# Raw FFN weights held in the score stacks' region, weight splits moved ahead of the scores, own k and q high parts made on GpSimd

**Profiler page.** One profiled execution on the slowest core, in us unless ns is written; L12 is line 12 of the kernel. 1 busy time (PEld: TensorE's weight loads), 2 busy tenths in 40 slices (PEclk: granted clock), 3 DMA queues, 4 the chain that ended last, 5 costly groups with the idle time before them and its releaser, 6 DMA issues.

```text
span 215.5 us, 3736 instructions; the slowest of 8 cores (212.2 to 215.5 us)
## 1 busy us (share of the span) xinstructions
PE 183.3 (85%) x1352; PEld 120.0 (56%) x1352; DVE 164.2 (76%) x395; ACT 132.1 (61%) x241; POOL 53.0 (25%) x66
## 2 busy tenths in 40 slices
PE   8928669899999999998779979698679949869992
PEld 8923223375444444775675547447569848626551
DVE  4938669687995289999999979998297845995045
ACT  2689439659597957879468585551997497500000
POOL 3300110079801345764678500000000000000000
PEclk9996996999999999999988999879999988969998
DMA  5999321400435858770531064306000000000004
GB/s 158 178 261 374 97 109 24 170 3 0 151 116 174 202 134 201 186 255 5 177 120 49 0 169 181 140 6 195 3 0 3 3 3 0 3 3 0 3 24 175
DMA packets 8583, 21.84 MB, mean 101 GB/s; under 512 B 1008, under 2 KB 4336, under 8 KB 7408
## 3 DMA queue, kind: packets, MB, share of 16 engines
q1 hardware_dynamic: 8416, 21.50, 33.6%
q10 hardware_dynamic: 144, 0.02, 0.2%
HBM read 17.32 MB, written 1.05 MB: 85 GB/s over the span
## 4 chain that ended last, share of the span: by engine, by line
DVE 44%; PE 26%; ACT 16%; issue 9%; POOL 2%; DMA 2%; DVEq 0%; ACTq 0%; POOLq 0%
PE main L465 6%; DVE kvq_up L1085 6%; PE main L709 5%; PE main L428 4%; PE sc_ps L709 3%; ACT stacks L743 3%; DVE kd_region L1334 3%; DVE ln L1013 2%; DVE low_max L1108 2%; DVE att_h L1326 2%; DVE att_h L1151 2%; ACT kvq_up L743 2%; DVE ln L1014 2%; DVE att_h L1146 2%; DVE gate_region L1085 2%
## 5 line engine op out<-in xcount | busy, mean ns | idle before, releaser
L558 PE MATMUL main<-pre_v,gate_region 128*128 128x256 f16 x88 | 13.7, 279 | 7.0 <-ACT pre_v L726 3.5
L465 PE MATMUL main<-xto_region,kvq_up 128*128 128x512 f16 x84 | 18.4, 379 | 0.0
L1391 POOL TENSOR_TENSOR tmp<-kd_region,tmp 128x512 f16<-128x512 f32 x7 | 10.8, 1545 | 21.8 <-DVE xb L1038 16.1
L726 ACT ACTIVATE att_h<-kd_region 128x256 f16<-128x256 f32 x22 | 9.1, 413 | 9.8 <-DVE kd_region L1334 9.4
L558 PE MATMUL main<-pre_v,kvq_up 128*128 128x256 f16 x88 | 14.3, 289 | 0.0
L558 PE MATMUL sc_ps<-pre_v,gate_region 128*128 128x256 f16 x88 | 14.1, 286 | 0.0
L1085 DVE SCALAR_TENSOR_TENSOR kvq_up<-raw,w_scale,kvq_up 128x1024 f16<-128x1024 f32 (+2 forms) x8 | 12.9, 1629 | 1.4 <-ACT kvq_up L726 1.4
L709 PE MATMUL main<-stacks,att_h 128*128 128x512 f16 x44 | 11.5, 421 | 2.8 <-DVE att_h L1326 2.8
L558 PEld LDWEIGHTS main<-pre_v,gate_region 128*128 128x128 f16 x88 | 8.3, 101 | 9.8 <-issue 7.1
L558 PE MATMUL sc_ps<-pre_v,kvq_up 128*128 128x256 f16 x88 | 13.7, 280 | 0.0
L465 PEld LDWEIGHTS main<-xto_region,kvq_up 128*128 128x128 f16 x84 | 8.2, 98 | 9.5
(11 more groups left out here) (233 smaller groups left out, 466.6 us busy)
## 6 DMA issues: line engine op xcount, KB each, us to landing
raw<-w_gate SPq DMA_DIRECT2D x2, 1024.0 KB, 7.0
raw<-w_up SPq DMA_DIRECT2D x2, 1024.0 KB, 7.9
stacks<-tmp SPq DMA_DIRECT2D x12, 128.0 KB, 2.3
stacks<-gate_region SPq DMA_DIRECT2D x12, 128.0 KB, 2.3
xa<-x_pre SPq DMA_DIRECT2D x2, 512.0 KB, 7.7
raw<-w_v SPq DMA_DIRECT2D x2, 512.0 KB, 13.2
xb<-x_own SPq DMA_DIRECT2D x1, 1024.0 KB, 15.0
raw<-w_q SPq DMA_DIRECT2D x1, 1024.0 KB, 15.4
```

Of the source, the lines that this page charges most:

```text
L465: last = nc.tensor.matmul(ps[:], weight(m, s, c)[:, g * P:(g + 1) * P], a[w][:, c, :], start=(c == 0 and n == 0), stop=(c == DC - 1 and n ...
L558: last = nc.tensor.matmul(ps[:, i * HALF:(i + 1) * HALF], weight(m, w, c)[:, cc * P:(cc + 1) * P], x2t[part][:, cc, tok], start=(part == 0 ...
L726: copy = lambda dst, src, **k: nc.scalar.activation(dst, src, ACT.Copy, **k)
L1391: sub = lambda out_, a, b: nc.gpsimd.tensor_tensor(out_, a, b, ALU.subtract)
```

**Starting point.**

| what | value |
|---|---|
| median of 3 runs (lowest, highest) | 218.16 us (216.63, 219.49) |
| the profiled execution: its time, its span | 217.35 us, 215.5 us |
| spans of the 8 cores, granted clock | 212.2 to 215.5 us, 0.947 to 0.959 |
| busy: PE, DVE, ACT, POOL | 183.3 (85%), 164.2 (76%), 132.1 (61%), 53.0 (25%) us |
| chain that ended last, by engine | DVE 44%, PE 26%, ACT 16%, issue 9% |
| look at a piece of 2048 columns (L1108) | 1.22 us |
| scales chain of gate0 and up0 on VectorE | from 77.10 to 80.42 us |
| load of raw up0 issued | 61.22 us |

**Computes.**

```python
def attention(x):                       # x: normalized, 1024 x 512; 16 heads of 32
    q, k, v, u = split(x @ W_qkvu.T)    # q, k go through SiLU
    for each block:                     # linear attention with decay per head
        o = (q * q_decay) @ kv + ((q @ k.T) * diag_decay) @ v
        kv = block_decay * kv + (k * k_decay).T @ v
    o = o * rsqrt(mean(o * o) + 1e-6)
    return (u * o) @ W_out.T
def ffn(x):                             # INTER = 1408
    g = (x @ gate_w.T) * gate_s
    u = (x @ up_w.T) * up_s
    return ((silu(g) * u) @ down_w.T) * down_s
x = x + attention(layernorm(x))
x = x + ffn(layernorm(x))
```

**Change tried.** Raw `o`, `gate0` and `up0` are loaded into three quarters of `stacks` (`STAGED`), and the other pieces have fixed ring buffers (`IN_RING`) that are waited for by name (`RING_AFTER`). The k stack is built after the low part of `o`, the q stack after the low part of `up0`. The high parts of own k and q are made by GpSimd instead of ScalarE, q's parts lie in `att_h`, and squares, norms, highs, lows and looks of the weights stand earlier in the engines' orders.

```diff
-IN_RING = [("k0", "k1", "k2"), ("v0", "v1")] + [(p[0],) for p in PIECES if p[1] not in "kv" and p[0] not in OWN_RAW]
+IN_RING = {"k0": 0, "k1": 0, "k2": 0, "v0": 1, "v1": 1, "q": 2, "u": 0, "gate1": 1, "up1": 2, "gate2": 0, "down2": 2}
+RING_AFTER = {"u": ("k0", "k1", "k2"), "gate1": ("v0", "v1"), "up1": ("q",), "gate2": ("u",), "down2": ("up1",)}
+STAGED = {"o": 1, "gate0": 2, "up0": 3}
-FFN_LOOKS = {1: ("up1",), 7: ("gate2",), 9: ("up2",), 17: ("down0",)}
+FFN_LOOKS = {7: ("gate2",), 9: ("up2",), 17: ("down0",)}
-        q_parts = parts(gate_region, PIECE, [HG, TOK])
+        q_parts = parts(att_h, 1024, [HG, TOK])
...
# SyncE
-            for piece in ("q", "u", "o", "gate0", "up0"):
+            load("q")
+            wait_raw(sp, PIECE_NO["q"])
+            for piece in ("u", "o", "gate0", "up0", "gate1", "up1", "gate2"):
                 load(piece)
             sp.wait_ge(pe["stp"], 1)
+            sp.wait_ge(*low_done("o"))
             stack(k_parts, k_stack, (0, 1, 0), k_stacked, k_lo)
+            sp.wait_ge(*low_done("up0"))
             stack(q_parts, q_stack, (0, 0, 1), q_stacked, q_lo)
-            load("gate1")
-            load("up1")
...
-            load("gate2")
# TensorE
             prefix_state(3)
+            norms("o")
             feature_major("ko", "k", xto, 1)
...
-            norms("o")
             feature_major("qo", "q", xto, 1)
+            norms("gu0")
             feature_major("qo", "q", xto, 2)
             feature_major("qo", "q", xto, 3)
-            norms("gu0")
...
+            norms("gu1")
             scores(0)
...
                 if c == 2:
-                    norms("gu1")
                     g_transposes(0)
# ScalarE
+            square("gu0", ["gate0"])
             for g in range(HG):
-                silu_own("ko", k_t, k_parts[0], g, SC_K, IK, k_hi)
-                if g == 0:
-                    square("o")
+                silu_own("ko", k_t, g, SC_K)
+                if g == 1:
+                    high("o")
-                if g == 2:
-                    square("gu0", ["gate0"])
+            square("gu0", ["up0"])
             for g in range(HG):
-                silu_own("qo", q_t, q_parts[0], g, SC_Q, IQ, q_hi)
+                silu_own("qo", q_t, g, SC_Q)
                 if g == 1:
-                    square("gu0", ["up0"])
-            high("o")
+                    square("gu1", ["gate1"])
+                if g == 2:
+                    high("gate0")
+            high("up0")
             v_high("vo", v_own, 0, NT)
             act.wait_ge(k_stacked, STACK_DMAS)
             kd_high(NT)
+            square("gu1", ["up1"])
             v_high("vo", v_own, 1, NT + 1)
-            high("gate0")
             kd_high(NT + 1)
             v_high("vo", v_own, 2, NT + 2)
-            high("up0")
...
-            square("gu1", ["gate1"])
+            high("gate1")
# chunk loop on ScalarE: high("up1") after chunk 0, square("gu2", ["gate2"]) after chunk 1;
# squares of up1, gate2 and highs of gate1, up1 leave their places at chunks 0, 2 and 3
# VectorE
             for g in range(HG):
                 kq_low(k_t, k_parts, g, IK, k_hi, k_lo)
-                if g == 2:
+                if g == 0:
                     in_turn(powers("o"))
...
+            low("o")
             for g in range(HG):
                 kq_low(q_t, q_parts, g, IQ, q_hi, q_lo)
-            in_turn(gate_up_scales(0))
+                if g == 1:
+                    in_turn(gate_up_scales(0))
+            low("gate0")
             v_low("vo", v_own, 0, NT)
             kd_own_made(0)
-            low("o")
+            low("up0")
             v_low("vo", v_own, 1, NT + 1)
             kd_own_made(1)
-            low("gate0")
+            look("gate0")
+            look("up0")
             v_low("vo", v_own, 2, NT + 2)
             kd_own_made(2)
+            in_turn(gate_up_scales(1))
             weigh(0, 0)
             weigh(0, 1)
             p_low(0, 0)
-            look("gate0")
             for c in range(1, NT):
...
                 if c == 3:
-                    in_turn(gate_up_scales(1))
...
                 if c == 1:
                     p_low(c, 1)
-                    low("up0")
-                    look("up0")
+                    low("gate1")
+                    look("gate1")
...
-            low("gate1")
-            look("gate1")
+            low("up1")
+            look("up1")
# GpSimd
+            def own_high(kind, src, dst, g, inv_, done):
+                pool.wait_ge(freed[kind], g + 1)
+                nc.gpsimd.tensor_scalar(dst[:, g, :], src[:, g, :], inv_, 1.0, ALU.mult, ALU.mult).then_inc(done, 1)
+            for g in range(HG):
+                own_high("ko", k_t, k_parts[0], g, IK, k_hi)
             pool.wait_ge(q_decay_ready, 1)
             for g in range(HG):
+                own_high("qo", q_t, q_parts[0], g, IQ, q_hi)
                 pool.wait_ge(q_lo, g + 1)
                 mul(q, q, q_decay ...)
```

**Forecast.** The prediction took VectorE to bound the chunk loop and first FFN steps, with the q stack's building at risk: 218.2 + 12 lost before the scores - 8 given back = 222 us, 80% range 215 to 229.

**After the run.** The edit cost 6.3% of the run time.

| | before | changed |
|---|---|---|
| runs | 216.63 to 219.61 us | 231.51 and 232.86 us |
| ratio, 95% interval | | 1.063 (1.048 to 1.078) |
| profiled execution: time, span of the slowest core | 217.35, 215.5 us | 231.51, 229.7 us |
| busy, slowest core: PE, DVE, ACT, POOL | 183.3, 164.2, 132.1, 53.0 us | 187.6, 166.2, 126.5, 61.1 us |
| chain that ended last: DVE, PE, ACT, POOL | 44, 26, 16, 2% | 37, 24, 18, 8% |

The change makes the kernel 6% slower. The engines did the same work, but for the eight highs that went from ScalarE to GpSimd; the time is waiting.

What follows compares the result with a forecast made beforehand.

Steps and rivals of the forecast that it cites:

- The first scores come 9 to 13 us late, say 12: Ahead of the chunk loop: q stack first issued at 86 to 91, first scores at 96 to 100, 12 us lost.
- 19.2 us of work ahead of the stack: VectorE's lows, powers, scales and product after the state's product at 63.04, so the q stack at 82.3 at the earliest.
- The reasons given for that delay: Before the q stack: it waits for up0's low, behind VectorE's work and GpSimd's highs; ScalarE's high of o waits too.
- GpSimd's highs in turn with its decay products: Ahead of the q stack: high some 1.2 us, low 0.75, product 1.26; four rounds about 13 us, weight lows behind them.
- about 8 us come back in the chunk loop and the FFN: Looks, second scales chain, a low and ScalarE work leave these VectorE-bound stages, first weighting starts sooner: worth about 8 us.
- A busy share of 98% in 10 us slices: Chunk loop and first FFN steps: VectorE busy 9.8 of 10 us at 100 and 130, so taken to bound them.

**Why the prediction was wrong.**

The main cause of the 6.3%: splits of FFN and output weights were put ahead of the own tokens' k, q and v steps on ScalarE and VectorE, which keep their order, and the q stack was made to wait for the last of them. With own k, q and v ahead again, the stack's wait for weights lifted, the highs on ScalarE and the later looks and scales back in the chunk loop, but the early loads, the early squares of o, gate0 and gate1 and the early split of o kept, the ratio fell from 1.063 to 1.004 and the first scores from 99.9 to 87.1 us (86.5 before the change). Put back one on top of another, the pieces gave: the stack's wait lifted, 1.063 to 1.046; VectorE's looks, scales and later lows back in the loop, 1.039; the highs on ScalarE, 1.027; own k and q ahead of the weights, 1.02 in one run, so nothing clear; own v ahead of gate0, 1.004. In another order the shares would differ; own v ahead of gate0 was not tried alone.

- **The first scores come 9 to 13 us late, say 12.** Nearly right: 13.4 us in the median of the cores (86.5 to 99.9), with the q stack issued at 90.2, inside the predicted 86 to 91. That VectorE had 19.2 us of work ahead of the stack, with waits on top, was of the right kind.
- **The reasons given for that delay** were right only in part. Lifting the stack's wait for the low of up0 brought 3.7 us of the 13.7 us (1.063 to 1.046), and the scores moved 4.0 us although the stack moved 5.8. A second limit was missed altogether: TensorE's banks wait for the own v lows, which stood behind the low of gate0. With the q stack issued at 77.5 the scores still came at 93.4 (92.5 on a core with a granted clock of 0.953, where the stack was issued at 76.8); moving the v steps ahead of gate0 (and the squares of up1 behind) brought them to 87.1.
- **GpSimd's highs in turn with its decay products were priced at 1.2 us each and about 13 us for four rounds.** Mis-sized, and the total came near by luck: with no other wait in it a high took 0.69 us and a round 2.8 us (75.58 to 78.39 on core 0), 11 for four; but from the first q high to the end of the last q low there it took 13.2 us (71.75 to 84.97), since ScalarE's last q SiLU stood behind a high of gate0 that waited 5.6 us for its scales, which the prediction had not counted. Putting the highs back on ScalarE alone gave 1.061 against 1.063, nothing that the intervals tell apart; with the stack's wait for weights lifted and VectorE's order undone first, it gave 2.6 us.
- **The step that failed: about 8 us come back in the chunk loop and the FFN, because VectorE bounds them.** Next to nothing came back. In the medians of the eight cores the first scores came 13.4 us later and the span is 13.3 us longer (214.1 to 227.5): 0.1 us returned. Core 0 got back 1.5: there the stretch from first scores to first FFN matmul grew by 1.1 us (43.2 to 44.3), the FFN steps shrank by 2.2 (57.7 to 55.5), the rest by 0.4: 14.0 + 1.1 - 2.2 - 0.4 = 12.5, the difference of its spans. VectorE did lose 3.8 us of work in the loop (34.25 to 30.41), but it then idled 6.0 us instead of 1.25. TensorE also began the loop at its lower clock (granted 0.50 from 100.8 to 103.8), behind a wait of 4.1 us: the first 16 score matmuls took 1.86 us instead of 1.05, the 12 behind them 3.52 instead of 2.75.

What it idled for is in the waits that opened in the loop. VectorE of the changed kernel, core 0:

```profile
112.80 1.23 DVE L1147 TENSOR_TENSOR att_h<-att_h 128x1024 f16<-128x1024 f32 x1 [1.98 <-ACT att_h L725]
...
126.83 0.69 DVE L1114 SCALAR_TENSOR_TENSOR tmp<-main,tmp 128x512 f16<-128x512 f32 x1 [1.80 <-ACT tmp L725]
...
135.10 2.54 DVE L1172 SCALAR_TENSOR_TENSOR o_sb<-u_sb,rms,o_sb 128x512 f32<-128x512 f32 x1 [0.83 <-POOL rms L1475]
```

The first is ScalarE's high of the probabilities behind a copy of u whose product TensorE now made late; the second the gated output's high; the third GpSimd's chain of 1-column operations that makes the gate. Before the change, with the looks and the second scales chain in its list, VectorE's longest wait in the loop was 0.5 us; that this work is what hid the others' chains is read from the order of the rows and was not tried by itself. A busy share of 98% in 10 us slices said that VectorE was hardly idle, not that the others ended far ahead of it. By the medians of the cores, the stretch from the first weighting to the end of the FFN steps took 98.9 us before the change and 98.1, 98.9 and 98.5 us in three kernels with this work back in it (the stack's wait for weights lifted; the highs on ScalarE too; own k, q and v ahead too), against 98.1 us in the changed kernel and 97.1 us in the changed kernel with the stack's wait lifted. The pulled-ahead work was worth at most 1.8 us there.

With the delay as measured and 0.1 instead of 8, the sum is 218.2 + 13.4 - 0.1 = 231.5 us, as measured; the range of 215 to 229 ended below. What stays open: how the two limits ahead of the scores share the delay, since they overlap (moving the highs back gave nothing clear alone and 2.6 us behind two other steps), and what the lower clock behind TensorE's waits costs by itself.

**What to carry to other kernels.**

Ask of each weight operation moved ahead not only whether its engine has time there, but which data-path operation stands behind it in that engine's order and whose data it waits for: a 2 us operation that waits 5.9 us for its scale holds up everything behind it. Work taken from the busiest engine returns only down to the next chain; before counting it as gain, look how close the others' waits end (here the waits that opened were up to 2.0 us each, and of 8 us 0.1 came back in the median of the cores). When several limits lie over each other, lift them one on top of another; alone, putting own k and q first or moving the highs back showed no gain at all.

**What the runs showed of the hardware.**

GpSimd and VectorE can hold each other. In the changed kernel on core 0 a high of 128x512 took 0.70 us at 58.27, but 2.29 us at 59.62, when VectorE was in a weight low of 2.35 us from 59.01 to 61.36; a product took 3.30 us at 85.05 instead of 1.28, beside a low from 84.89 to 87.24. Each held one ended 0.55 to 1.1 us behind VectorE's low, as if it had barely begun. Where GpSimd was first, VectorE was held: a product begun at 51.10 took 1.27 us, as one with no overlap does, and the weight low that VectorE began at 51.50 took 3.02 us instead of 2.35.

```profile
51.10 1.27 POOL L1374 TENSOR_TENSOR att_h<-att_h,gate_region 128x512 f32<-128x512 f32 x1
51.50 3.02 DVE L1081 SCALAR_TENSOR_TENSOR kvq_up<-raw,w_scale,kvq_up 128x2048 f16<-128x2048 f32 x1 [1.06 <-ACT kvq_up L725]
...
58.27 0.70 POOL L1429 TENSOR_SCALAR tmp<-xa,sc_out 128x512 f16<-128x512 f32 x1
59.01 2.35 DVE L1081 SCALAR_TENSOR_TENSOR wu_region<-raw,w_scale,wu_region 128x2048 f16<-128x2048 f32 x1
59.62 2.29 POOL L1429 TENSOR_SCALAR tmp<-xa,sc_out 128x512 f16<-128x512 f32 x1 [0.66 <-ACT xa L786]
...
81.53 1.28 POOL L1374 TENSOR_TENSOR xb<-xb,att_h 128x512 f32<-128x512 f32 x1 [2.44 <-DVE att_h L1132]
...
84.89 2.35 DVE L1081 SCALAR_TENSOR_TENSOR gate_region<-stacks,w_scale,gate_region 128x2048 f16<-128x2048 f32 x1
85.05 3.30 POOL L1374 TENSOR_TENSOR xb<-xb,att_h 128x512 f32<-128x512 f32 x1 [0.87 <-DVE att_h L1132]
```

The Trainium skill, GPSIMD Engine Reference, section Specifications, says that GpSimd shares its SBUF interfaces with VectorE and contends with VectorE instructions that have two SBUF inputs; the weight low is one (raw and high), and the trace agrees, 2.29 against 0.70 us.

TensorE can pay twice for a wait. In the changed kernel on core 0 it waited 3.3 us for a v low, and its next 12 matmuls took 5.30 us instead of 2.75. In the windows below, the first while 12 such matmuls ran before that wait and the second while the 12 behind it ran (columns: span, then busy us of PE, PEld, DVE, ACT, POOL, granted clock, DMA), the granted clock was 1.00 and 0.50, that is, TensorE's two levels of 2.4 and 1.2 GHz.

```profile
81.40:84.10 2.70, 2.70 (x16) 1.33 (x14) 0.04 (x1) 2.70 (x3) 1.89 (x2) 1.00 0.25 57
87.90:93.20 5.30, 5.30 (x13) 1.93 (x14) 3.87 (x4) 3.56 (x10) 2.93 (x2) 0.50 0.21 47
```

The kernel with own v ahead of gate0 had no such wait and took 2.76 us. The Trainium skill, TensorE: Matmul & The Clock Gate, Part 1, describes a clock that drops when the array has been idle; the trace agrees, 0.50 behind the wait of 3.3 us. Not every stretch at the lower clock stands behind such a wait: in the kernel before, on core 0, the clock was 0.83 from 110 to 120 us, where TensorE was busy 9.88 us.
